# Masked attention on one core: the mask of every second step written into the score banks by DVE and ACT

### Which function is being tuned?

```python
adj = jnp.maximum(adjacency_matrix, eye)
q = jnp.einsum('nd,hdk->hnk', node_matrix, Wqs)      # k and v in the same way
scores = jnp.einsum('hqk,hmk->hqm', q, k) * kd ** (-0.5)
scores = scores + IDENTITY_BIAS * eye - MASK_VAL * (1.0 - adj)
att = jax.nn.softmax(scores, axis=-1)
return jnp.einsum('hqm,hmk,hko->qo', att, v, Wo)
...
deg = adj.sum(axis=1)
dis = (deg + EPS) ** (-0.5)
a_norm = dis[:, None] * adj * dis[None, :]
return (a_norm @ x) @ W.T + b
```

### What does the change do?

In heads 1 to 7 every odd step has its two mask matmuls replaced: the scaled mask is written into the score buffer first, by DVE where the step's number leaves 1 after division by 4, by ACT where it leaves 3, and the score matmuls add onto it. ACT does so right after the exponential two steps earlier, ahead of the rounding; DVE does so one step earlier, behind the drains of the step's first slot. POOL takes the low half of every step.

```diff
     def pool_step(h, s):
-        return h == 0 or s % 4 != 1
+        return True
+
+    def seeded(n):
+
+        return n >= ST and n % 2 == 1
+
+    def act_seeds(n):
+        return seeded(n) and n % 4 == 3
+
+    def seeds(n):
+
+        return sum(seeded(k) and act_seeds(k) == act_seeds(n) for k in range(n + 1))
...
+            def seed(n):
+
+                b, pair = n % ST // MP, n % MP
+                act.wait_ge(exp_done, n - 1)
+                a.activation(scores_ps[n % 2][:, :, :], mask_T[:, 2 * pair:2 * pair + 2, b * QB:(b + 1) * QB],
+                             ACT.Copy, scale=MASK_STEP).then_inc(mask_seeded_act, 1)
...
                     a.activation(prob(n), sc_flat(n), ACT.Exp).then_inc(exp_done, 1)
+                    if n + 2 < H * ST and act_seeds(n + 2):
+                        seed(n + 2)
...
+            def seed(n):
+
+                b, pair = n % ST // MP, n % MP
+                dve.wait_ge(exp_done, n - 1)
+                v.tensor_scalar(scores_ps[n % 2][:, :, :], mask_T[:, 2 * pair:2 * pair + 2, b * QB:(b + 1) * QB],
+                                MASK_STEP, None, ALU.mult).then_inc(mask_seeded, 1)
...
                     drains(4 * n)
+                    if n + 1 < H * ST and seeded(n + 1) and not act_seeds(n + 1):
+                        seed(n + 1)
...
+                if a == 0 and seeded(n):
+                    pe.wait_ge(mask_seeded_act if act_seeds(n) else mask_seeded, seeds(n))
...
-                m.matmul(dst, kA(par)[:, k], qA(par)[:, q], start=True, stop=False)
-                m.matmul(dst, kB(par)[0:65, k], qB(par)[0:65, q], start=False, stop=False)
-                last = m.matmul(dst, mask_id[:, :], mask_T[:, t, q], start=False, stop=True)
+                m.matmul(dst, kA(par)[:, k], qA(par)[:, q], start=not seeded(n), stop=False,
+                         skip_group_check=seeded(n))
+                last = m.matmul(dst, kB(par)[0:65, k], qB(par)[0:65, q], start=False, stop=seeded(n),
+                                skip_group_check=seeded(n))
+                if not seeded(n):
+                    last = m.matmul(dst, mask_id[:, :], mask_T[:, t, q], start=False, stop=True)
```

More of the change, by code:

```diff
@@ L294, in adj_preln_kernel @@
         scores_ready = sem("scores_ready")
+        mask_seeded = sem("mask_seeded")
+        mask_seeded_act = sem("mask_seeded_act")
         exp_done = sem("exp_done")
```

### What does the profiler show before the change?

One profiled execution on the slowest core, in us unless ns is written; L12 is line 12 of the kernel. 1 busy time (PEld: TensorE's weight loads), 2 busy tenths in 40 slices (PEclk: granted clock), 3 DMA queues, 4 the chain that ended last, 5 costly groups with the idle time before them and its releaser, 6 DMA issues.

```text
span 927.4 us, 23922 instructions
## 1 busy us (share of the span) xinstructions
PE 845.8 (91%) x10084; PEld 516.9 (56%) x10084; DVE 626.3 (68%) x1595; ACT 615.7 (66%) x617; POOL 455.2 (49%) x226
## 2 busy tenths in 40 slices
PE   2648999699999999999999999999999997987998
PEld 2324556365655565556656655655565655764455
DVE  7756874566677767766777776677667784677512
ACT  5568975477777767766877776677678875763310
POOL 0004565375555555555655565466556566772200
PEclk9779999899999999999999999999999998999999
DMA  9694413333523433433335334333435340000002
GB/s 294 229 347 164 147 69 82 99 119 108 142 95 115 127 104 116 135 111 106 130 119 135 104 125 126 103 115 115 127 104 177 116 137 1 2 2 1 1 23 69
DMA packets 42283, 105.26 MB, mean 113 GB/s; under 512 B 11328, under 2 KB 18368, under 8 KB 40128
## 3 DMA queue, kind: packets, MB, share of 16 engines
q1 hardware_dynamic: 42144, 103.73, 35.3%
q10 hardware_dynamic: 32, 0.00, 0.0%
HBM read 82.18 MB, written 10.49 MB: 100 GB/s over the span
## 4 chain that ended last, share of the span: by engine, by line
PE 69%; DVE 16%; ACT 7%; issue 4%; DMA 3%; SPq 1%; ACTq 0%; POOL 0%; DVEq 0%
PE aux_ps L983 10%; PE scores_ps L1019 9%; PE scores_ps L1018 9%; PE scores_ps L1017 9%; DVE junk L714 6%; PE acc_ps L1040 5%; PE acc_ps L1036 5%; PE acc_ps L1038 5%; PE aux_ps L956 4%; PE aux_ps L966 2%; DVE work L845 2%; PE scores_ps L1124 2%; PE aux_ps L1083 2%; ACT work L525 2%; PE scores_ps L1143 1%
## 5 line engine op out<-in xcount | busy, mean ns | idle before, releaser
L449 POOL TENSOR_TENSOR work<-work 128x1024 f16<-128x1024 f32 x200 | 431.6, 2159 | 383.5 <-ACT work L532 383.4
L714 DVE CUSTOM_DVE_ANT_0 junk<-aux_ps,mask_row 128x512 bf16<-128x512 f32 x464 | 300.8, 687 | 126.3 <-PE aux_ps L983 118.8
L525 ACT ACTIVATE work<-scores_ps 128x1024 f32<-128x1024 f32 x256 | 261.7, 1022 | 182.9 <-PE scores_ps L1019 174.8
L532 ACT ACTIVATE work<-work 128x1024 f16<-128x1024 f32 x256 | 270.5, 1057 | 23.2
L1040 PE MATMUL acc_ps<-values,work 128*128 128x65 f16 x2048 | 221.4, 196 | 0.0
L1036 PE MATMUL acc_ps<-values,work 128*128 128x65 f16 x2048 | 220.4, 193 | 0.0
L1038 PE MATMUL acc_ps<-values,work 128*128 128x64 f16 x2048 | 220.4, 193 | 0.0
L1036 PEld LDWEIGHTS acc_ps<-values,work 128*128 128x128 f16 x2048 | 192.9, 99 | 31.5 <-issue 0.8
L1038 PEld LDWEIGHTS acc_ps<-values,work 128*128 128x128 f16 x2048 | 190.6, 97 | 34.0 <-issue 0.8
L1017 PE MATMUL scores_ps<-packs 128*128 128x512 f16 x512 | 194.6, 380 | 8.4 <-DMA packs<-c_turned 8.4
L1018 PE MATMUL scores_ps<-packs 65*128 65x512 f16 x512 | 195.9, 383 | 0.0
(11 more groups left out here) (131 smaller groups left out, 655.9 us busy)
## 6 DMA issues: line engine op xcount, KB each, us to landing
mask_row<-mask_rows SPq DMA_DIRECT2D x112, 512.0 KB, 3.3
heads_out<-in_adj_dram SPq DMA_DIRECT2D x16, 1024.0 KB, 6.2
packs<-split_hi SPq DMA_DIRECT2D x56, 128.0 KB, 2.3
mask_rows<-packs SPq DMA_DIRECT2D x12, 512.0 KB, 2.9
packs<-split_lo SPq DMA_DIRECT2D x28, 128.0 KB, 2.3
work<-in_x_dram SPq DMA_DIRECT2D x4, 512.0 KB, 5.5
mask_rows<-mask_row SPq DMA_DIRECT2D x4, 512.0 KB, 5.7
packs<-in_x_dram SPq DMA_DIRECT2D x1, 2048.0 KB, 10.9
```

The source lines that it names most:

```text
L449: g.tensor_tensor(prob_lo(n), prob(n), prob_hi(n), ALU.subtract).then_inc(lo_pool, 1)
L525: a.activation(prob(n), sc_flat(n), ACT.Exp).then_inc(exp_done, 1)
L532: a.activation(prob_hi(n), prob(n), ACT.Copy).then_inc(hi_done, 1)
L714: v.tensor_tensor_reduce(out=junk[:, c * QB:(c + 1) * QB], in0=aux_ps[:, c, :], in1=rows[:, quarter * QB:(quarter + 1) * QB], scale=1.0, s ...
```

### What were the times without the change?

| what | value |
|---|---|
| time, median of 3 | 928.04 us (925.55 to 929.46) |
| profiled execution: time, span | 929.24 us, 927.4 us |
| granted TensorE clock, mean of the span | 0.976 |
| PE busy | 845.8 us (91%) |
| DVE busy | 626.3 us (68%) |
| ACT busy | 615.7 us (66%) |
| POOL busy | 455.2 us (49%) |
| chain that ended last | PE 69%, DVE 16%, ACT 7%, issue 4%, DMA 3% |

### Faster or slower?

Change in run time: -1.3%.

The changed kernel took 915.67 us (914.39 to 916.85) beside 928.75 us for the kernel before: a ratio of 0.9865, with a 95% interval of 0.9837 to 0.9894. That is 13 us faster, on the forecast side and inside the range; the gain is a little over half of the 23 us that the point stood for. The profiled execution's span went from 927.4 to 914.3 us.

The account below looks back on a forecast made before the run. PE was taken as the bound where the change acts: 48 us saved at most, minus 24 for the buffer chain (8) and late DVE writes (18, partly overlapping), leaves 24, 904 us. Forecast 905 us, 887 to 927 with 8 chances in 10.

Parts of the forecast that it names:

- the place of DVE's write in its queue: DVE's write behind first-slot drains of maxima ends over 1 us after PE wants the buffer: about 22 times 0.8, 18 us.
- the forecast's 24: Gain left over the whole kernel: 48 us of dropped matmuls minus 24 us of losses, giving 904 us.
- the 48 us: Two 512-column matmuls of 0.22 us dropped in each of 112 steps on PE, 224 in all: 48 us at most.
- the odd probability buffer's chain: Exponential, mask write, rounding, low half limit four steps to 9.9 us, 2.48 a step; loses some 8 us over seven heads.
- the move of the low halves to POOL: DVE swaps 56 low halves of 1.22 us for 56 equal writes, load hardly moving; POOL subtracts 2.15 us every step.
- The strongest way to the other side: DVE's write late in nearly all 56 cases, stalling auxiliary matmuls; with POOL's chain eats 48 us, near 934; slower 0.12.

### Why the forecast had the side and the range right, and the gain too large

**The main cause of the gain.** The change takes 224 matmuls of 0.216 us, 48 us, from TensorE (PE), which was the bound, and moves DVE's low halves to POOL. Leaving the matmuls out with nothing in their place, and with POOL taking all low halves, made the kernel 36.5 us faster. The writes that replace them gave 23 of these back, so 13 us remained: 928.75 to 915.67 us.

**The main cause of the loss: the place of DVE's write in its queue.** The forecast put it behind the first slot's drains (DVE's reading of the auxiliary banks that PE fills) and priced it at 18 us (22 late writes of 0.8 us). Moving that one call ahead of the drains made the changed kernel 16.0 us faster, 899.63 us, and PE's waits for the write went from 23.9 us in 25 cases to 1.8 us in 4. The mechanism was right; that the size came out so near is in part luck. The forecast took all late cases for drains of maxima (row maxima of the next head's scores); two of them were drains of values of 2.5 us, in heads 2 and 4, where PE stood still for 2.56 us each. With the write moved in these two places alone the kernel took 909.81 us, 5.9 us less, which leaves 10 us for the maxima. The notes called the Trainium skill say, in "TensorE: Matmul & The Clock Gate", section "What's actually happening", that the clock has two levels and depends on how busy the engine has been; the trace agrees, with a granted clock of 0.50 for some 6 us behind the stand-still in head 2. With only the last head put back as before the change, head 2 had the same stand-still and no fall of the clock, and took 88.4 us in place of 90.9: that stretch at the lower clock cost 2.5 us.

**Why the gain fell 11 us short of the forecast's 24: mostly the last head.** The forecast counted that head like the other six, which gives it 3.4 of the 24 us; it became 6.7 us longer, 99.5 instead of 92.8 us, which makes 10. Heads 1 to 6 gained 15.6 us in the profiled executions, of 20.6 on the same count. In the last head PE is not the bound: leaving out its 32 matmuls, worth 6.9 us, with nothing in their place shortened that head by 1.7 us, to 91.1. POOL taking all low halves, alone, lengthened it by 4.1 us, to 96.9. Putting that head back as it was, low halves included, made the changed kernel 6.6 us faster, 909.09 us.

The timeline of the last head of the changed kernel, DVE, PE and POOL, shows how it hangs together:

```profile
738.49 1.23 DVE L873 TENSOR_SCALAR scores_ps<-mask_T 128x1024 f32<-128x1024 bf16 x1 [1.61 <-ACT work L545]
739.63 3.23 DVE L834 TENSOR_SCALAR mask_T<-mask_T 128x2048 bf16<-128x2048 bf16 x2
742.78 2.61 DVE L854 TENSOR_SCALAR mask_row<-wqk 128x1024 f16<-128x1024 f32 x1
...
746.57 5.15 DVE L834 TENSOR_SCALAR mask_T<-mask_T 128x2048 bf16<-128x2048 bf16 x2
...
753.96 0.42 DVE L785 CAST values<-heads_out 128x512 f16<-128x512 f32 x1
...
755.66 1.03 PE L1107 MATMUL aux_ps<-id,values 128*128 128x128 f16 x8 [7.76 <-POOL values L458]
...
745.54 5.63 POOL L462 TENSOR_TENSOR work<-work 128x1024 f16<-128x1024 f32 x2 [0.69 <-ACT work L554]
...
754.45 1.15 POOL L458 TENSOR_TENSOR values<-heads_out,values 128x512 f16<-128x512 f32 x1 [3.29 <-DVE values L785]
```

DVE works without a pause from 738.49 to the cast at 753.96, POOL's split of the head outputs waits for the cast, and PE stands still for 7.76 us (6.2 us in the kernel before). Over the whole head PE's waits are 16.6 us, where they were 6.6. Part of DVE's time is POOL's doing. The second pair of restored mask tiles (L834) took 5.15 us beside two of POOL's subtractions; in the kernel before, where it starts with POOL idle, it took 1.29 us:

```profile
762.60 1.29 DVE L812 TENSOR_SCALAR mask_T<-mask_T 128x2048 bf16<-128x2048 bf16 x2
...
763.21 2.65 POOL L449 TENSOR_TENSOR work<-work 128x1024 f16<-128x1024 f32 x1 [2.34 <-ACT work L532]
```

DVE's 16 restores from the last head on together took 20.9 us in the changed kernel, 15.3 in the kernel before, and 15.3 again with the last head put back. That POOL's subtractions slow DVE's restores is thus shown; how the 6.7 us divide between this, DVE's writes and the granted clock, 0.93 in the mean of that head where it was 0.96, is not.

**The term that was not to be had in full: the 48 us.** The forecast took PE for the bound throughout, and looked for losses only where the writes go. With the matmuls out and no writes at all, 12 of the 48 us did not come.

- By heads, with POOL taking all low halves, these 12 us lie at the end: heads 1 to 5 gained 7.4 us each in the mean, of which POOL's share alone brings 1.9, head 6 gained 0.4 us (DVE waited there once for 5.3 us for a transfer), and the last head lost 3.1.
- DVE's drains hold a quicker PE up as well. With the matmuls out, PE's weight loads waited 28.1 us for them between 180 and 690 us, against 7.7 with the matmuls in and POOL taking the low halves. In the changed kernel these waits are 22.3 us, no more than before the change (23.3): there PE waits for the write instead. Once the write is moved ahead of the drains they are 35.7 us. In the quickest kernel measured, 892.63 us (DVE's write ahead of the drains, ACT's behind its rounding, the last head as before), cutting the drains of maxima to half their columns brought another 11.8 us. The kernel before was not run with such drains, so this does not show how much of the 48 us they took.

**The term that was too large: the odd probability buffer's chain, 8 us.** The forecast saw exponential, write, rounding and low half of one buffer as a limit of 2.48 us a step (its terms, 5.4 and 4.4 us for four steps, make 2.45). The exponential did wait for POOL, 12.1 us between 250 and 770 us, but with DVE's write ahead of the drains and the last head as before, moving ACT's write behind its rounding, which shortens that chain by 1.03 us in every fourth step, gained only 1.9 us (892.63 against 894.51 us, with overlapping intervals). POOL's part of the chain does not show as a net cost: with POOL taking all low halves, and nothing else changed, the kernel before became faster.

**The term that had the wrong sign: the move of the low halves to POOL.** The forecast let DVE's load stay equal and saw in the move only a longer chain. Alone it made the kernel 5.0 us faster: with 56 low halves of 1.22 us out of DVE's queue, PE's weight loads waited 7.7 us for drains between 180 and 690 us in place of 23.3. Together with the matmuls out it was worth 12.6 us (903.88 to 891.24).

**The strongest way to the other side** was late writes in nearly all 56 cases and a POOL chain that eats the rest. The writes were late in 25 of the 56 cases, and the chain cost little, so it did not come about; yet DVE's half of the change was indeed a loss as placed: with ACT's half alone the kernel took 907.28 us, 8.4 us less than with both.

So the time fell inside the range by terms that partly cancel: a chain priced too high and a move of low halves that brought 5 us instead of nothing, against a last head that lost where it was to gain.

What stays open: why the clock fell behind the stand-still in head 2 of the changed kernel and not behind the same stand-still with the last head put back. The two kernels do the same work up to there.

### What carries over to other kernels?

When work is taken from the engine that is the bound, first ask what the other engines' queues allow at the quicker pace: leaving the work out with nothing in its place measures that ceiling, here 24 us of 48 with the low halves left on DVE and 36 with POOL taking them. Work given to an engine that works its queue in order, as DVE does in these timelines, belongs ahead of anything in its queue that waits for the engine one wants to feed; one call moved up a few lines was worth 16 us. Look at the stages apart: a head with other side work on DVE and POOL turned the same change from a gain of up to 6 us into a loss of 7.

### What did the runs show of the hardware?

A stand-still of PE of 2.56 us was followed by the lower clock in three cases out of four: in heads 2 and 4 of the changed kernel, and in head 4 but not in head 2 of the kernel with the last head put back. Nor did the clock always fall at once: in head 4 of the changed kernel PE had been at work again since 505.98 us when it fell. Windows of the changed kernel:

```profile
503.40:506.00 2.60, 0.04 (x2) 0.06 (x2) 2.36 (x2) 1.40 (x2) 1.03 (x1) 1.00 0.01 3
506.00:507.00 1.00, 1.00 (x5) 0.46 (x6) 0.00 (x0) 0.00 (x0) 1.00 (x1) 1.00 0.00 0
507.00:508.00 1.00, 1.00 (x15) 0.72 (x13) 0.63 (x3) 0.96 (x1) 0.09 (x1) 0.58 0.00 0
508.00:509.00 1.00, 1.00 (x18) 0.84 (x16) 0.68 (x4) 0.97 (x2) 0.00 (x0) 0.50 0.00 0
```

The slow stretch was about 3 us here and 6 us in head 2, behind the same wait.

POOL's subtraction, 2.15 us in the mean, took 2.58 us while DVE restored mask tiles in the last head:

```profile
739.69 5.16 POOL L462 TENSOR_TENSOR work<-work 128x1024 f16<-128x1024 f32 x2 [0.25 <-ACT work L554]
```

DVE pays more: a restore of 128x2048 takes 0.68 us where POOL is idle and up to 2.63 us where it starts beside a running subtraction. The Trainium skill names a cause that would fit, in "GPSIMD Engine Reference", section "1. Specifications": the engine shares its SBUF interfaces with VectorE. The traces agree in that both engines are slower side by side; that it is the interfaces, no run here shows.
